# GroupNorm and summed depthwise convolutions on one core: VectorE takes the low part before the statistics, GpSimd forms the rest's low part behind its high part, the norm chain runs one channel earlier

## What was changed

VectorE calls `low` before the statistics and the aggregation of a channel, where it came after them. GpSimd calls `rest_low` directly behind `rest_high`, where the sum of the second half stood between the two. The steps of the norm chain (aggregation, spread, variance, root, reciprocal, scale) come one channel earlier in every group but the first, and 16 statistics of a group in place of 14 are taken a group ahead. At the start the small loads are shared out differently between the queues, with the bias loads of the Sync queue behind the first chunk of x; the first seven statistics come before the preparation of the weights; some small VectorE operations of that preparation are fused; and GpSimd's start-up work is put in another order.

```diff
--- before.py
+++ after.py
@@ -68,23 +68,23 @@
     STAT = 112
     PER = PIX // STAT
     NSTAT = NCH * PER
-    LATE = 3
+    LATE = 2

     SAVES_AT = NCH
     BANDS_AT = {NCH + 1: 0, NCH + 2: 1, NCH + 3: 2}
     N_AWAKE = 20

-    N_SMALL = 5
-    N_EARLY = 2 * PER
+    N_SMALL = 8
+    N_EARLY = 16

     LAST = GROUPS * CG - 1
     LAST_PIECES = ((0, 2), (2, 3), (3, 4))

-    SPREAD_AT = 5
-    VAR_AT = 5
-    ROOT_AT = 5
-    RECIP_AT = 6
-    SCALE_AT = 6
+    SPREAD_AT = 4
+    VAR_AT = 4
+    ROOT_AT = 4
+    RECIP_AT = 5
+    SCALE_AT = 5

     PAD_STEPS = {6: (0, 0), 7: (0, 1), 9: (1, 0), 10: (1, 1)}
     PAD_STEPS_LAST = {1: (2, 0), 2: (2, 1)}
@@ -357,9 +357,10 @@
                 sp.dma_start(bass.AP(bias_strip.tensor, 0, [[RUN, NB], [NB * RUN, 2], [1, RUN]]),
                               bstrip[:, :, :, :, :, :]).then_inc(bias_saved, 16)

-            for dst, src, n in small[N_SMALL:]:
-                load_small(sp, dst, src, n)
             for e in range(AHEAD):
+                if e == 1:
+                    for dst, src, n in small[N_SMALL:]:
+                        load_small(sp, dst, src, n)
                 if e == SAVES_AT:
                     save()
                 if e in BANDS_AT:
@@ -417,17 +418,11 @@
                                             base=0, pattern=[[-1, P]], channel_multiplier=1).then_inc(ident_ready, 1)
             nc.gpsimd.memset(strip[:, :, :, :, :].bitcast(fp32), 0.0).then_inc(strip_zeroed, 1)
             nc.gpsimd.memset(rstrip[:, :, :, :, :, :].bitcast(fp32), 0.0).then_inc(rstrip_zeroed, 1)
-            for j in range(1, XRING):
+
+            def zero_slot(j):
                 nc.gpsimd.memset(xin[:, j, :, 0:HALO], 0.0).then_inc(slots_zeroed, 1)
                 nc.gpsimd.memset(xin[:, j, :, HALO + PIX:SLOT], 0.0).then_inc(slots_zeroed, 1)

-            pool.wait_ge(rstrip_zeroed, 1)
-            pool.wait_ge(strip_ready, 1)
-            for part, kind in enumerate((0, 1, 0)):
-                for w in range(REST):
-                    taps = strip[:, IR - TAPS:, :, kind, OW - TAPS + PAD - w:]
-                    filled = nc.gpsimd.tensor_copy(rstrip[:, part, w, IR - TAPS:, :, 1:1 + TAPS - PAD + w], taps)
-            filled.then_inc(rstrip_ready, 1)
             pool.wait_ge(ident_ready, 1)
             nc.gpsimd.tensor_copy(ident16[:, :], ident[:, :]).then_inc(copy_ready, 1)
             nc.gpsimd.tensor_scalar(ones_at[:, 0:1], ident[:, KP:KP + 1], XSCALE, None, ALU.mult).then_inc(const_step, 1)
@@ -439,6 +434,19 @@
                                   ones_at[CONST_AT:P, 0:1].unsqueeze(2).to_broadcast([P - CONST_AT, 3, (NT - 1) * P]))
             nc.gpsimd.tensor_copy(xT[CONST_AT:P, :, (NT - 1) * P:NT * P],
                                   ones_at[CONST_AT:P, 1:2].unsqueeze(2).to_broadcast([P - CONST_AT, 3, P])).then_inc(const_ready, 1)
+            pool.wait_ge(const_ready, 1)
+            for j in range(1, XRING - 1):
+                zero_slot(j)
+
+            pool.wait_ge(rstrip_zeroed, 1)
+            pool.wait_ge(strip_ready, 1)
+            for part, kind in enumerate((0, 1, 0)):
+                for w in range(REST):
+                    taps = strip[:, IR - TAPS:, :, kind, OW - TAPS + PAD - w:]
+                    filled = nc.gpsimd.tensor_copy(rstrip[:, part, w, IR - TAPS:, :, 1:1 + TAPS - PAD + w], taps)
+            filled.then_inc(rstrip_ready, 1)
+            pool.wait_ge(rstrip_ready, 1)
+            zero_slot(XRING - 1)

             def pads(g, k, side):

@@ -492,8 +500,6 @@
                 pool.wait_ge(scale_step, step + 5)
                 nc.gpsimd.tensor_scalar(nrm[:, 1:2], nrm[:, 0:1], mv[:, 0:1], -1.0, ALU.mult, ALU.mult).then_inc(norm_ready, 1)

-
-            pool.wait_ge(const_ready, 1)
             pool.wait_ge(outside_ready, 1)
             pool.wait_ge(recip_ready, 1)
             scale_and_shift(0)
@@ -511,6 +517,7 @@
             pads(0, 2, 1)

             def steps(g):
+                late = 1 if g == 0 else 0
                 for i in range(CG):
                     n = g * CG + i
                     g2, i2, there = later(g, i, 4)
@@ -518,6 +525,7 @@
                         normalise_last(g2, i2)
                         if i2 % CHUNK == 0:
                             rest_high(g2, i2 // CHUNK)
+                            rest_low(g2, i2 // CHUNK)
                     if n < LAST:

                         pool.wait_ge(first_done, n + 1)
@@ -525,9 +533,7 @@
                         xs = x_half(g % XRING, i, 1)
                         nc.gpsimd.tensor_tensor(xs, xs, y[:, i % 2, :].rearrange("p (r w) -> p r w", w=WIDTHS[1]),
                                                 ALU.add).then_inc(sum_done, 1)
-                    if there and i2 % CHUNK == 0:
-                        rest_low(g2, i2 // CHUNK)
-                    if i == SCALE_AT and not last_group(g):
+                    if i - late == SCALE_AT and not last_group(g):
                         pool.wait_ge(recip_ready, g + 2)
                         scale_and_shift(g + 1)
                         pool.wait_ge(norm_ready, g + 2)
@@ -614,7 +621,7 @@
                     if there:
                         high(g2, i2)
                     if not last_group(g):
-                        if i == ROOT_AT:
+                        if i - late == ROOT_AT:
                             standard_deviation(g + 1)

             for g in range(GROUPS):
@@ -694,6 +701,8 @@
                     nc.vector.scalar_tensor_tensor(out=xs, in0=c_half(1), scalar=chan[:, n:n + 1], in1=xs,
                                                    op0=ALU.mult, op1=ALU.add).then_inc(first_done, 1)

+            for s in range(PER):
+                statistics(0, s)
             dve.wait_ge(weights_loaded, 160)
             nc.vector.tensor_tensor(outer7[:, :, :, :], k7h[:, :, :].unsqueeze(3).to_broadcast([NB, CHUNK, 7, 7]),
                                     k7w[:, :, :].unsqueeze(2).to_broadcast([NB, CHUNK, 7, 7]), ALU.mult)
@@ -711,23 +720,22 @@
             link(nc.vector.scalar_tensor_tensor(out=bia[:, 1, :], in0=bia[:, 0, :], scalar=-1.0, in1=bia[:, 0, :],
                                                 op0=ALU.mult, op1=ALU.max))

-            link(nc.vector.tensor_tensor(kmax[:, :], kmax[:, :], bia[:, 1, :], ALU.max))
-            link(nc.vector.tensor_scalar(kmax[:, :], kmax[:, :], 1e-30, None, ALU.max))
+            link(nc.vector.scalar_tensor_tensor(out=kmax[:, :], in0=kmax[:, :], scalar=1e-30, in1=bia[:, 1, :], op0=ALU.max, op1=ALU.max))
             link(nc.vector.reciprocal(krec[:, :], kmax[:, :]))
-            link(nc.vector.tensor_scalar(krec[:, :], krec[:, :], KSCALE, None, ALU.mult))
-            link(nc.vector.tensor_tensor(kabs[:, :, :], flat, krec[:, :].unsqueeze(2).to_broadcast([NB, CHUNK, 49]), ALU.mult))
+            link(nc.vector.scalar_tensor_tensor(out=kabs[:, :, :], in0=flat, scalar=KSCALE,
+                                                in1=krec[:, :].unsqueeze(2).to_broadcast([NB, CHUNK, 49]), op0=ALU.mult, op1=ALU.mult))
             dve.wait_ge(strip_zeroed, 1)
             hi, lo = [strip[:, IR - TAPS:, :, part, OW - TAPS:].rearrange("p a c b -> p c a b") for part in range(2)]
             scaled = kabs[:, :, :].rearrange("p c (a b) -> p c a b", b=TAPS)
             link(nc.vector.tensor_copy(hi, scaled))
             nc.vector.tensor_tensor(lo, scaled, hi, ALU.subtract).then_inc(strip_ready, 1)
             nc.vector.tensor_scalar(chcol[:, :], kmax[:, :], 1.0 / (KSCALE * XSCALE), None, ALU.mult).then_inc(chcol_ready, 1)
-            link(nc.vector.tensor_tensor(bia[:, 0, :], bia[:, 0, :], krec[:, :], ALU.mult))
+            link(nc.vector.scalar_tensor_tensor(out=bia[:, 0, :], in0=bia[:, 0, :], scalar=KSCALE, in1=krec[:, :], op0=ALU.mult, op1=ALU.mult))
             link(nc.vector.tensor_copy(bhi[:, :], bia[:, 0, :]))
             nc.vector.tensor_tensor(blo[:, :], bia[:, 0, :], bhi[:, :], ALU.subtract).then_inc(bias_ready, 1)

             dve.wait_ge(sums_ready, 2)
-            for s in range(NSTAT):
+            for s in range(PER, NSTAT):
                 last = statistics(0, s)
             last.then_inc(stat_step, 1)
             aggregate(0)
@@ -745,33 +753,34 @@

             def steps(g):
                 first = g == 0
+                late = 1 if first else 0
                 more = [g + d < GROUPS for d in range(3)]
                 if first:
                     pieces = [(1, s) for s in range(PER, NSTAT)] + [(2, s) for s in range(N_EARLY)]
-                    a, b = NSTAT - PER, LATE + 1
+                    a, b = NSTAT - PER, LATE + late + 1
                     upto = [a * (i + 1) // b if i < b else a + N_EARLY * max(0, i - 5) // (CG - 6) for i in range(CG)]
                 else:
                     pieces = [(1, s) for s in range(N_EARLY, NSTAT)] + [(2, s) for s in range(N_EARLY)]
                     upto = [2, 4, 5, 7, 8, 9, 11, 13, 15, 17, 19, 21]
                 for i in range(CG):
-                    if more[1] and i == SPREAD_AT:
```

(18 more changed lines are left out.)

## The program it belongs to

```python
# x: (32, 384, 56, 56) float32
def _gn(v, G=32, eps=1e-5):
    g = v.reshape(B_, G, C_ // G, H_, W_)
    m = jnp.mean(g, axis=(2, 3, 4), keepdims=True)
    s = jnp.var(g, axis=(2, 3, 4), keepdims=True)
    return ((g - m) / jnp.sqrt(s + eps)).reshape(v.shape)

bias = (b77 + b53 + b35)[None, :, None, None]
conv = dwconv(x, w77, 3, 3) + dwconv(x, w53, 2, 1) + dwconv(x, w35, 1, 2) \
     + dwconv(dwconv(x, w7w, 0, 3), w7h, 3, 0) + dwconv(dwconv(x, w5w, 0, 2), w5h, 2, 0) + bias
out = x + conv(_gn(x))          # dwconv: depthwise, 384 channels
```

## Baseline

| | before |
|---|---|
| time, median of 3 runs | 1260.17 us (1260.11 to 1260.97) |
| profiled execution, its own time | 1260.03 us |
| profiled execution, span | 1258.2 us |
| TensorE matmul (PE) busy | 1183.2 us, 94% |
| TensorE weight load (PEld) busy | 1168.1 us, 93% |
| VectorE (DVE) busy | 1138.9 us, 91% |
| ScalarE (ACT) busy | 1044.6 us, 83% |
| GpSimd (POOL) busy | 1040.8 us, 83% |
| moved by DMA | 396.18 MB, mean 315 GB/s |
| granted TensorE clock | 0.999 |

### Its profile

The page is one execution under the profiler, slowest core; times in us unless marked ns, Lnnn a source line. Parts: engine busy times, 40 slices in busy tenths (PEclk is TensorE's granted clock), DMA queues, the critical chain, the costliest instruction groups (busy, mean ns, idle before and its releaser), DMA issues.

```text
span 1258.2 us, 37862 instructions
## 1 busy us (share of the span) xinstructions
PE 1183.2 (94%) x14676; PEld 1168.1 (93%) x14676; DVE 1138.9 (91%) x1726; ACT 1044.6 (83%) x1195; POOL 1040.8 (83%) x1463
## 2 busy tenths in 40 slices
PE   1799999999999999999999999999999999999998
PEld 1699999999999999999999999999999999999997
DVE  8799999999999999999999999999999999999965
ACT  2688888888888888888888888888888888888886
POOL 5688888988888988888988888888888888888885
PEclk9999999999999999999999999999999999999999
DMA  8998989898989898989888989888989888898543
GB/s 316 341 347 318 330 320 333 323 321 323 328 321 343 316 328 317 333 318 338 320 326 317 332 321 337 315 322 329 326 327 332 320 324 328 324 330 327 191 180 155
DMA packets 139493, 396.18 MB, mean 315 GB/s; under 512 B 19402, under 2 KB 31147, under 8 KB 139316
## 3 DMA queue, kind: packets, MB, share of 16 engines
q1 hardware_dynamic: 138660, 393.43, 85.8%
q10 hardware_dynamic: 656, 0.34, 0.1%
HBM read 238.13 MB, written 155.58 MB: 313 GB/s over the span
## 4 chain that ended last, share of the span: by engine, by line
PE 68%; DVE 11%; POOL 8%; issue 5%; ACT 4%; DMA 2%; SPq 1%; ACTq 0%; POOLq 0%
PE cps L823 28%; PE tps L795 23%; PE cps L834 14%; DVE xL L681 3%; POOL xin L526 3%; DVE bns L653 3%; ACT xT L559 3%; POOL xin L447 2%; PE tps L792 2%; DVE triple L658 2%; ACT y L565 2%; POOL z L455 2%; DVE xin L688 1%; DVE spread L661 1%; POOL zr L476 1%
## 5 line engine op out<-in xcount | busy, mean ns | idle before, releaser
L823 PE MATMUL cps<-band,xT 122*128 122x168 f16 (+1 forms) x6912 | 618.9, 234 | 1.2 <-DMA rband<-rest_strip 1.2
L526 POOL TENSOR_TENSOR xin<-xin,y 128x490 f32<-128x490 f32 x383 | 437.5, 1142 | 165.7 <-ACT y L565 152.0
L681 DVE TENSOR_TENSOR xL<-tps,xT 120x1152 f16<-120x1152 f32 x384 | 515.0, 1341 | 3.3 <-ACT xT L559 3.3
L823 PEld LDWEIGHTS cps<-band,xT 122*128 122x128 f16 x6912 | 505.6, 97 | 1.9 <-DMA rband<-rest_strip 1.4
L559 ACT ACTIVATE xT<-tps 120x1280 f16<-120x1280 f32 x384 | 470.9, 1226 | 19.6 <-PE tps L792 16.8
L795 PE MATMUL tps<-ident,z 128*120 128x128 f32 x3456 | 441.6, 273 | 18.6 <-DVE xL L681 16.3
L795 PEld LDWEIGHTS tps<-ident,z 128*120 128x120 f32 x3456 | 374.3, 137 | 25.0 <-issue 19.9
L653 DVE BATCH_NORM_STATS2 bns<-xin 128x6 f32<-128x448 f32 x672 | 386.5, 613 | 7.5 <-DMA xin<-in_x_dram 7.5
L552 ACT ACTIVATE z<-xin,norm 128x720 f32<-128x720 f32 x384 | 377.6, 984 | 13.1 <-POOL xin L447 13.0
L565 ACT ACTIVATE y<-cps,chan 128x490 f32<-128x490 f32 x383 | 256.6, 670 | 149.1 <-PE cps L834 149.1
L834 PE MATMUL cps<-band,xL 122*128 122x168 f16 (+1 forms) x3456 | 372.9, 234 | 1.4 <-DVE xL L681 1.4
(11 more groups left out here) (75 smaller groups left out, 182.9 us busy)
## 6 DMA issues: line engine op xcount, KB each, us to landing
out_dram<-xin SPq DMA_DIRECT2D x380, 392.0 KB, 3.8
xin<-in_x_dram SPq DMA_DIRECT2D x192, 560.0 KB, 6.2
xin<-in_x_dram SPq DMA_DIRECT2D x192, 476.0 KB, 6.9
band<-taps_strip SPq DMA_DIRECT2D x96, 252.0 KB
rband<-rest_strip SPq DMA_DIRECT2D x96, 78.8 KB
band<-taps_strip SPq DMA_DIRECT2D x186, 4.5 KB
band<-bias_strip SPq DMA_DIRECT2D x96, 5.2 KB
out_dram<-xin SPq DMA_DIRECT2D x4, 196.0 KB, 2.3
```

The costliest lines, as they stand in the source:

```text
L526: nc.gpsimd.tensor_tensor(xs, xs, y[:, i % 2, :].rearrange("p (r w) -> p r w", w=WIDTHS[1]), ALU.add).then_inc(sum_done, 1)
L681: nc.vector.tensor_tensor(xL[0:KP, i % 3, :], tps[0:KP, i % 2, 0:NT * P], xT[0:KP, i % 3, 0:NT * P], ALU.subtract).then_inc(lo_ready, 1)
L823: nc.tensor.matmul(dst[:, :, col:col + cols], xT[0:KB, i % 3, t * P:(t + 1) * P], mats[part][:, :, 0:cols], start=(t, part) == (spans[h][0 ...
```

## Forecast, written ahead of the run

TensorE, busy 94% of the span, was taken as the bound: 1260.2 - 33.5 (two waits) - 1 (start) = 1225.7 us, with about 2 us coming back as short waits: 1228 us, range 1220 to 1243.

## Measured

The kernel now needs 3.6% less time.

| | before | after |
|---|---|---|
| time, median | 1260.30 us (1260.11 to 1260.97, 4 runs) | 1214.73 us (1213.47 to 1217.68, 4 runs) |
| profiled execution, its own time | 1260.03 us | 1217.68 us |
| profiled execution, span | 1258.2 us | 1215.6 us |
| matmul (PE) busy | 1183.2 us, 94% | 1173.0 us, 96% |
| weight load (PEld) busy | 1168.1 us, 93% | 1170.5 us, 96% |

The ratio is 0.9641, 95% interval 0.9622 to 0.9660: 45.6 us faster.

What follows compares the result with a forecast made beforehand.

Steps and rivals of the forecast that it cites:

- That both waits go and nothing takes their place: Long middle: TensorE's waits for the rest's low part and VectorE's low part, once each per channel group, lose their causes.
- The 1.1 us by which the rest's low part was to come earlier: GpSimd: forming it before the second half's sum brings it up to 1.1 us earlier, more than the 0.66 us wait.
- The price of the waits, 33.5 us: TensorE, long middle: removing waits of 0.66 and 0.42 us in each of 31 groups gains 33.5 us.
- The 2 us that a tighter VectorE would hand back: VectorE, at 91% busy, gets tighter, so about 2 us of the gain comes back as short waits.
- The 1 us from the start: Start: x loads about 1 us earlier in the queue and a shorter weights' chain gain 1 us.
- The strongest counter-argument: VectorE's low part waits for ScalarE's high part, 73 us new idle; about 1272 us, called unlikely; chance of slower 0.07.

## Looking back

### Why the gain was larger than predicted

**The main cause.** TensorE sets the pace, and before the change it waited twice in every group of 12 channels: for the rest's low part (GpSimd formed it only after the sum of a second half) and for VectorE's low part (which stood behind the statistics and the aggregation). With only GpSimd's order changed the kernel took 1234.15 us, with only VectorE's order changed 1241.47 us, with both 1213.91 us, against 1260.93 us before: gains of 26.8, 19.5 and 47.0 us. The whole change measured 1214.73 us, so no gain is left for the earlier norm chain or the new start.

**That both waits go and nothing takes their place: right.** The prediction named the two waits, and why each would end. In the changed kernel TensorE is never idle between 120 and 1160 us. The 1.1 us by which the rest's low part was to come earlier covers the wait at its true price too, 0.9 us each.

**The price of the waits, 33.5 us: wrong, and this is the step that failed.** The prediction took the idle time of the matmuls, 0.66 and 0.42 us per group, times 31 groups. The idle time of the weight loads, in rows of the same view, was 0.90 and 0.59 us, or 27.9 and 18.4 us over 31 groups, together 46.3 us; the runs gave 26.8 and 19.5 us, again 46.3. Of the 13 us that the forecast missed, this one term makes 12.8. A single wait shows it: the spacing of two convolutions was 3.88 us with it and 3.03 us without, 0.85 us, where the weight load stood idle for 0.89 us and the matmul row for 0.64 us. Over the middle 1040 us the lost time by the pace of the matmuls is 40.5 us, the weight loads' idle time 41.0 us and the matmuls' idle time 29.5 us.

The matmul row reads low because matmul records overlap: in the kernel before, 3456 transposes of 273 ns each would be 943 us, yet the group is busy for 441.6 us. When the next one is late, the last record runs on for a while alone, and that stretch counts as busy although the engine has begun to lose time. In the single wait above, the late transpose started 0.64 us after the record ahead of it had ended; one channel on, without a wait, it started 0.17 us before that end, and the idle column leaves out this 0.17 us. That the tail of the record is the mechanism is read from these rows; no run changed it by itself. The Trainium skill says in Perfetto Trace Analysis, in the note at its head, that matmul busy time is a bad metric for how close a kernel is to roofline, "because matmuls are pipelined", and to use the weight loads' busy share (and the share of peak FLOP/s) instead; for the cost of a wait, this trace points the same way, with 41.0 us of weight-load idle time against 40.5 us lost. The same page of the Trainium skill, section Tensor Engine Instruction (MATMUL, LD_WEIGHTS), says that the profiler estimates a matmul's end; no run here measured an end by itself.

**The 2 us that a tighter VectorE would hand back: did not come in the middle.** VectorE was busy for 1002.0 us between 120 and 1160 us and TensorE did not wait for it there once. In the first 100 us such waits did come: four for the first half to be read out, 1.7 us in all by the matmuls' row, which the kernel before did not have. The kernel before had four there in which a transpose waited for VectorE's low part, 4.2 us in all, and these are gone.

**The 1 us from the start: did not come.** The statistics of the first group were to end earlier, since x was loaded first. In the profiled executions they ended later: VectorE stood idle for 7.17 us until the first chunk landed, prepared the weights only then, and reached the aggregation at 27.15 us instead of 26.27. With the old start put back into the changed kernel the time was 1214.61 us against 1214.73, so the start is worth nothing that these runs can measure, with 4.2 us between the fastest and the slowest run of the changed kernel.

**The strongest counter-argument, 0.19 us of waiting for ScalarE's high part in each of 384 channels, 73 us in all: right to discount.** In the changed kernel VectorE waited for the high part 43 times between 100 and 1200 us, 9.3 us in total. So the wait does not repeat from channel to channel. The reason given, that a late first half meets a high part which is already there, fits this and was not tested by itself. With the two moves alone it was 27.8 us in 72 waits, and the kernel was as fast. The price put on this case, 1272 us, does not follow from its terms: 20 us on top of the 1260.2 us of the kernel before make 1280 us.

### What to carry to other kernels

Price a wait of TensorE by the idle time of its weight loads, or by the spacing of equal pieces of work with and without it; the matmul row read 0.24 and 0.17 us less per wait than the weight loads' row, and by it the two moves would have been worth 33.5 us where they gave 47.0, more than a quarter too little. Where an engine runs its operations in program order, as GpSimd did here (the sum from 643.04 us, the rest's low part only at 644.15 us), put the result that the bounding engine waits for ahead of work that is awaited later: two moved calls were the whole 47 us here. Shortening the waits of an engine that the bounding engine doesn't wait for, as the earlier norm chain did, showed no gain.

### What the runs showed of the hardware that was not expected

At the start of the profiled execution of the changed kernel the granted clock fell to half for a while. The stretches 40 to 46 us, columns as above (PEclk is the third value from the end):

```profile
40.00:41.00 1.00, 0.00 (x0) 0.00 (x0) 1.00 (x1) 0.00 (x0) 0.44 (x1) 1.00 1.05 320
41.00:42.00 1.00, 0.76 (x6) 0.77 (x7) 1.00 (x2) 0.00 (x0) 0.00 (x0) 0.60 1.05 254
42.00:43.00 1.00, 1.00 (x9) 1.00 (x8) 0.96 (x2) 0.00 (x0) 0.00 (x0) 0.50 1.07 266
43.00:44.00 1.00, 1.00 (x10) 1.00 (x9) 0.00 (x0) 0.00 (x0) 0.00 (x0) 0.50 1.02 232
44.00:45.00 1.00, 1.00 (x8) 1.00 (x8) 0.00 (x0) 0.00 (x0) 0.00 (x0) 0.69 1.09 273
45.00:46.00 1.00, 1.00 (x12) 1.00 (x11) 0.00 (x0) 0.50 (x1) 0.36 (x1) 1.00 1.02 371
```

TensorE had waited 2.5 us for the first low part, until 41.24 us, after a wait of 1.6 us for a band load just before. Then the clock was 0.50, the lower of its levels (1.2 of 2.4 GHz), and four matmuls took 0.72 us that took 0.44 us from 46.90 us on. In the profiled execution of the kernel before, the same two waits were 1.2 and 1.4 us and the clock stayed at 1.00 there.

The fall does not belong to this kernel alone: the other four profiled executions have a stretch at 0.50 too. With GpSimd's order changed alone, VectorE's alone and both, it came between 38 and 40 us, at the same two waits (1.6 and 1.5, 1.9 and 2.6, 1.7 and 1.1 us). With the old start it came only at 55 us, after a wait of 2.0 us. But near 55 us a wait of 2.2 us in the kernel before, and one of 2.0 us with GpSimd's order changed alone, passed at 1.00. So the length of one wait does not tell whether the clock falls, and these runs leave open what does. The runs of the changed kernel spread over 4.2 us, from a mean clock of 1.000 (1213.47 us) to 0.997 (1217.68 us).
